# Column strips for the last groups of a mixture-of-experts router, with early vector work in another order

### Which function is being tuned?

```python
logits = (x @ wt.T + repeat(g @ wg.T, s)) / 2.0
scores = softmax(logits)
topk_w, topk_idx = top_k(scores, 2); topk_w /= topk_w.sum(-1) + 1e-20
y_all = einsum(leaky(x @ w_gate[e]) * (x @ w_up[e]), w_down[e])
p = leaky(x @ sw_gate) * (x @ sw_up) @ sw_down
return x + (sum_k topk_w * y_sel) + p
```

### What was edited?

From the sixth group on (`STRIPS_AT = 5`), each of the four router products of a group writes its own strip of 32 PSUM partitions, with the router weight padded to 32 columns, instead of adding up in one. The eviction then takes 128 rows, and a product with a constant selection matrix (128 x 8) takes the place of the transposes: it adds the strips and turns them. The squares of groups six to eight all go to ScalarE, three of eight stay on VectorE. The low half of the shared up weight is put one group earlier on VectorE, the high half of x ahead of the first measure on ScalarE, and the scales of twelve weight chunks after the sixth shared block.

```diff
+COLS = P // KH
+STRIPS_AT = 5
-        lt = gs_t[0:NE, :].rearrange("p (b t) -> p b t", b=2)
+        lt_all = gs_t[:, :].rearrange("p (b t) -> p b t", b=2)
+        wt_sb = scr[:, 2048:2048 + KH * COLS].rearrange("p (k e) -> p k e", k=KH)
...
-            for j in range(1, NG, 2):
+            for n, j in enumerate((1, 3, 5, 6, 7)):
                 act.wait_ge(xt_in[order[j]], 16)
                 A(dump[0], x_router(order[j]), ACT.Square, ...)
...
+            x_high(0)
             measure(gu(0))
-            x_high(0)
             measure(dn(0))
...
             for j, g in enumerate(order):
-                if j % 2 == 0:
+                if j in (0, 2, 4):
                     V.scalar_tensor_tensor(dump[1], x_router(g), 1.0, x_router(g), ...)
...
-                V.tensor_scalar(lt[:, j % 2, :], ps_lt[j % 2][0:NE, :], bias_sb[:, g:g + 1], 0.5,
+                rows = NE if j < STRIPS_AT else P
+                V.tensor_scalar(lt_all[0:rows, j % 2, :], ps_lt[j % 2][0:rows, :], bias_sb[0:rows, g:g + 1], 0.5,
                                 ALU.add, ALU.mult).then_inc(lt_ok, 1)
...
-                if j == 5:
+                if j == 4:
                     chunk_low(SU)
...
                     if s == KS + 1:
+                        chunk_scales(FIRST_E, FIRST_SUM, 3)
                         hot_tiles(0)
...
                     slots()
-                    chunk_scales(FIRST_E, FIRST_SUM, 3)
...
-                    last = nc.tensor.transpose(ps_log[:, c * NE:(c + 1) * NE], lt[:, j % 2, t * P:(t + 1) * P],
-                                               ident[0:NE, 0:NE])
+                    if j < STRIPS_AT:
+                        last = nc.tensor.transpose(ps_log[:, c * NE:(c + 1) * NE], lt_all[0:NE, j % 2, t * P:(t + 1) * P],
+                                                   ident[0:NE, 0:NE])
+                    else:
+                        last = mm(ps_log[:, c * NE:(c + 1) * NE], lt_all[:, j % 2, t * P:(t + 1) * P],
+                                  cst[:, C_SEL:C_SEL + NE], start=True, stop=True)
...
-                    last = mm(ps_lt[j % 2][0:NE, :], wt_sb[:, k, :], x_router(g)[:, k * GT:(k + 1) * GT],
-                              start=k == 0, stop=k == KH - 1)
+                    xk = x_router(g)[:, k * GT:(k + 1) * GT]
+                    if j < STRIPS_AT:
+                        last = mm(ps_lt[j % 2][0:NE, :], wt_sb[:, k, 0:NE], xk, start=k == 0, stop=k == KH - 1)
+                    else:
+                        last = mm(ps_lt[j % 2][k * COLS:(k + 1) * COLS, :], wt_sb[:, k, :], xk, start=True, stop=True,
+                                  tile_position=(0, k * COLS))
...
+    c[:, C_SEL:C_SEL + NE] = np.arange(P)[:, None] % COLS == np.arange(NE)[None, :]
```

More of the change, by code:

```diff
@@ L91, in split_count @@
     return n + 1
-C_ID, C_TRI, C_IOTA, C_REV, C_SCAN, C_TOK, C_W = 0, 128, 256, 384, 392, 648, 680
+C_ID, C_TRI, C_IOTA, C_REV, C_SCAN, C_TOK, C_SEL, C_W = 0, 128, 256, 384, 392, 648, 680, 688
 def moe_kernel(nc, x, xT, wtT, wgT, condT, w_gate, w_up, w_down, sw_gate, sw_up, sw_down, consts, out):
@@ L149, in moe_kernel @@
         ones = sb("ones", [P, P], BF16)
-        wt_sb = sb("wt_sb", [P, KH, NE])
         wg_sb = sb("wg_sb", [G, NE])
         cond_sb = sb("cond_sb", [G, NG])
-        bias_sb = sb("bias_sb", [NE, NG])
+        bias_sb = sb("bias_sb", [P, NG])
         pos = sb("pos", [P, TOPK, NC], I32)
@@ L624, in high @@
                     A(hi, v, C, scale=scale[:, n:n + 1]).then_inc(hi_ok, 1)
-            for j in range(1, NG, 2):
+            for n, j in enumerate((1, 3, 5, 6, 7)):
                 act.wait_ge(xt_in[order[j]], 16)
-                if j > 1:
-                    act.wait_ge(xsq_act, j // 2)
+                if n:
+                    act.wait_ge(xsq_act, n)
                 A(dump[0], x_router(order[j]), ACT.Square, accum_out=x_squares[:, j:j + 1]).then_inc(xsq_act, 1)
@@ L813, in x_scale @@
             def x_scale():
-                dve.wait_ge(xsq_act, NG // 2)
-                dve.wait_ge(xsq_dve, NG // 2)
+                dve.wait_ge(xsq_act, 5)
+                dve.wait_ge(xsq_dve, 3)
                 V.tensor_reduce(squares[:, X:X + 1], x_squares[:, :], AX.X, ALU.add).then_inc(xsum_ok, 1)
@@ L832, in _ @@
                     dve.wait_ge(bias_mm, 1)
-                    V.tensor_copy(bias_sb[:, :], ps_bias[0:NE, 0:NG]).then_inc(bias_ok, 1)
+                    then(V.memset(bias_sb[:, :], 0.0))
+                    V.tensor_copy(bias_sb[0:NE, :], ps_bias[0:NE, 0:NG]).then_inc(bias_ok, 1)
                     dve.wait_ge(bias_ok, 1)
@@ L1325 @@
     c[:, C_TOK:C_TOK + NC] = P * np.arange(NC)[None, :] + p[:, None] - T // 2
+    c[:, C_SEL:C_SEL + NE] = np.arange(P)[:, None] % COLS == np.arange(NE)[None, :]
     arrays = {
-        "x": x, "xT": lay(x.T), "wtT": lay(np.asarray(inputs[pre + "wt"]).T), "wgT": lay(np.asarray(inputs[pre + "wg"]).T),
+        "x": x, "xT": lay(x.T), "wtT": lay(np.pad(np.asarray(inputs[pre + "wt"]).T, ((0, 0), (0, COLS - NE)))), "wgT": lay(np.asarray(inputs[pre + "wg"]).T),
         "condT": lay(np.asarray(inputs["cond_64"]).T),
```

### What did one profiled run look like?

How to read it: one execution, slowest core, us unless ns; L and a number is a source line. 1 busy time by engine, 2 the same in 40 slices (tenths; PEclk the granted TensorE clock), 3 DMA queues, 4 the chain that set the end, 5 groups by cost and what they waited for, 6 DMA issues and landing times.

```text
span 586.1 us, 9625 instructions
## 1 busy us (share of the span) xinstructions
PE 568.5 (97%) x2594; PEld 280.3 (48%) x2594; DVE 412.4 (70%) x911; ACT 309.3 (53%) x595; POOL 172.5 (29%) x247
## 2 busy tenths in 40 slices
PE   5899999999999999999999999999999999999997
PEld 1224746556473444444434444444444465655646
DVE  2588788777887676667566666666664278797976
ACT  2667858243535676677676666666655221122220
POOL 0000000000344233323233322333200388776850
PEclk9999999999999999999999999999999999999999
DMA  8999949835638999999999999999993677989792
GB/s 284 401 385 377 334 144 323 286 109 181 229 83 186 245 264 252 262 260 263 228 251 247 259 210 232 247 233 261 237 203 100 231 235 232 369 314 349 239 328 82
DMA packets 176545, 145.86 MB, mean 249 GB/s; under 512 B 119728, under 2 KB 136112, under 8 KB 176496
## 3 DMA queue, kind: packets, MB, share of 16 engines
q1 hardware_dynamic: 165696, 109.85, 70.1%
q0 software_dynamic: 10800, 35.40, 20.3%
HBM read 89.24 MB, written 28.05 MB: 200 GB/s over the span
## 4 chain that ended last, share of the span: by engine, by line
PE 49%; DMA 14%; DVE 13%; SPq 9%; POOL 6%; ACT 5%; issue 4%; DVEq 0%; POOLq 0%; ACTq 0%
PE bank L1248 16%; PE bank L1182 14%; PE bank L1264 9%; PE bank L1197 6%; POOL wexp L575 5%; DMA htx<-in_xT 3%; SPq L448 3%; SPq L441 3%; PE bank L1161 2%; DMA wexp<-in_xT 2%; DVE wexp L806 2%; DMA htx<-in_w_up 2%; DMA htx<-gs_t 2%; DMA area<-in_w_up 1%; DVE gs_t L976 1%
## 5 line engine op out<-in xcount | busy, mean ns | idle before, releaser
L1264 PE MATMUL bank<-wexp,htx 128*128 x426 | 103.3, 379 | 2.9 <-issue 1.8
L1248 PE MATMUL bank<-wexp,xb 128*128 x432 | 99.0, 379 | 0.7 <-issue 0.7
L1248 PE MATMUL bank<-wexp,area 128*128 x420 | 96.4, 379 | 0.0
L1182 PE MATMUL bank<-xb,swgu 128*128 128x512 f16 x384 | 83.7, 379 | 0.4 <-DVE xb L853 0.4
L536 POOL COPY idx_e<-slot_tok 128x1 int32<-128x1 int32 x71 | 14.8, 209 | 235.1 <-DVE xb L988 119.4
L1182 PE MATMUL bank<-htx,swgu 128*128 128x512 f16 x384 | 83.7, 379 | 0.0
L540 POOL DMA_INDIRECT area<-in_x,idx_e x71 | 72.4, 1019 | 13.9 <-POOL idx_e L536 10.8
L575 POOL DMA_INDIRECT wexp<-slot_rows,idx_c x64 | 70.6, 1104 | 18.4 <-issue 11.6
L1264 PEld LDWEIGHTS bank<-wexp,htx 128*128 128x128 f16 x426 | 41.0, 98 | 55.1 <-issue 7.1
L1248 PEld LDWEIGHTS bank<-wexp,xb 128*128 128x128 f16 x432 | 41.7, 98 | 53.1 <-issue 4.0
L1248 PEld LDWEIGHTS bank<-wexp,area 128*128 128x128 f16 x420 | 40.8, 98 | 50.0 <-issue 1.5
(11 more groups left out here) (157 smaller groups left out, 687.4 us busy)
## 6 DMA issues: line engine op xcount, KB each, us to landing
slot_rows<-area SPq DMA_DIRECT2D x71, 256.0 KB, 3.6
htx<-in_xT SPq DMA_DIRECT2D x5, 1024.0 KB, 10.2
wexp<-in_w_gate SPq DMA_DIRECT2D x9, 512.0 KB, 8.8
wexp<-in_w_up SPq DMA_DIRECT2D x9, 512.0 KB, 9.6
area<-in_w_down SPq DMA_DIRECT2D x9, 512.0 KB, 5.8
wexp<-in_xT SPq DMA_DIRECT2D x4, 1024.0 KB, 13.9
acc<-in_xT SPq DMA_DIRECT2D x4, 1024.0 KB, 9.2
acc<-in_x SPq DMA_DIRECT2D x4, 1024.0 KB, 5.8
```

The source lines that it names most:

```text
L1182: last = mm(ps[b][:, :], swgu[:, which, wp, k, m * P:(m + 1) * P], xhl[:, xp, k, :], start=n == 0, stop=n == 3 * KH - 1)
L1248: last = mm(ps_gu[b][:, :], xts[b][:, xp * KH + k, :], w, start=n == 0, stop=n == 3 * KH - 1)
L1264: last = mm(ps_y[b][:, :], hts[:, b, hp * KM + m, :], w, start=n == 0, stop=n == 3 * KM - 1)
```

### How fast was the old version?

| what | value |
|---|---|
| median of three runs | 589.24 us (585.03 to 589.61) |
| profiled execution, its own time | 587.91 us |
| its span in the trace | 586.1 us |
| TensorE busy (PE) | 568.5 us, 97% of the span |
| VectorE busy (DVE) | 412.4 us, 70% |
| ScalarE busy (ACT) | 309.3 us, 53% |
| granted TensorE clock | 0.999 |
| DMA queue q1 | 109.85 MB, 70.1% of 16 engines |

### Faster or slower?

Change in run time: +0.75%.

The changed kernel is slower: 594.62 us (median of 20 runs, 589.71 to 598.10) against 589.25 us of the kernel before (20 runs, 585.03 to 593.35); ratio 1.0075, 95% interval 1.005 to 1.010.

The account below looks back on a forecast made before the run. TensorE was taken to bound the kernel once the shared experts' products begin, after a start waiting for the router. Gate and up starting 1.8 us earlier gave 589.24 - 1.8 = 587.4 us, stated as 587.2, range 583.2 to 590.2.

Parts of the forecast that it names:

- The gain that was forecast: Whole kernel: from 589.24 us to 587.2 us, resting on gate and up starting 1.8 us earlier.
- forecast start of 39.9 us: Gate and up on TensorE: starts near 39.9 us, 1.8 us earlier than the 41.66 us of before.
- The sum: TensorE from about 34.5 us: three selections and one strip product (3 x 1.5 + 0.9), done near 39.9 us.
- 34.5 in the sum: TensorE, end of the router: selection for group six begins from about 34.5 us.
- the last square of x: ScalarE: last two groups squared at 1.91 us each behind the high half, scale of x starting near 35.4 us.
- the 31.38 that the prediction took: ScalarE: the high half ends at 31.38 us; squares queue behind it, and VectorE's split can begin then.
- the forecast 1.8: Start of gate and up 1.8 us earlier, taken off the total: 589.24 - 1.8 gives 587.4 us.
- the 1.5 us given: Selection on TensorE: eight passes, some 1.5 us a group, from 188 ns for the nearest weight load.
- if later stages hand that on: Condition on the total: the change earns what it takes off the start of gate and up, if later stages keep it.
- The prediction's way to the other side: Router strips run one after another: selection costs 1.1 us more per group, start some 3.3 us later, 592.5 us; no own chance.
- the likeliest of the three chances: Whole kernel: within 1% 0.88, against faster by over 1% 0.08 and slower by over 1% 0.04.
- the upper bound of 590.2: Whole kernel: top of the forecast range 583.2 to 590.2 us around 587.2; times of before spread over 4.6 us.

Follow-up runs that it names:

- fillers: The changed kernel plus two unused fp32 products of 8 x 512 on TensorE behind the strips of the sixth and of the seventh group; 590.84 us against 590.28, ratio 1.0003.

### Why was the prediction wrong?

The main cause of the measured 1.0075 is two costs, a fall of TensorE's clock behind the strips and a shift of buffer addresses, with which the loads run slower. Taking away the first took 0.72% off the ratio, the second 0.65%, and each of them as the second to go about 0.5%; these ratios have intervals of 0.25 to 0.45% to each side, so the two steps of 0.5%, taken singly, are not clear of noise. The gain that was forecast, 2 us of 589.25, is 0.3%.

**The clock.** The prediction said that four strips side by side take about 0.9 us instead of 3.60 and that gate and up would start 1.8 us earlier. The first half held: 1.06 us. The step that failed is the one behind it, where the selections, the last strips and gate and up were summed at the durations of an engine at full clock. The faster strips left TensorE waiting 1.05 and 1.52 us for evictions by VectorE; at 36 us its granted clock fell from 1.00 to 0.50 and stayed there until after 48 us. A selection then took 1.87 us instead of 1.06, the last strips 1.94 instead of 1.06, and gate and up to the first down product 23.62 us instead of 20.74. In the trace gate and up missed its forecast start of 39.9 us by 3.9: the three selections and the last strips took 7.1 us in place of 5.4, and the first selection began at 36.73 us in place of 34.5. That later beginning is not the strips' doing: TensorE was 3.03 us late ahead of the first strip, 1.70 of them by an earlier fall of the clock, at 19 to 22 us, that only two of ten traces have. The sum had no such term, and whether the change causes it is open. Two runs show the cause. With four more router-sized products on TensorE in the gaps, and nothing else changed, the ratio to before went from 1.0075 to 1.0003; in its trace the clock stayed at 1.00 and the steps of the sum came out as forecast or shorter, the first selection at 34.66 us (34.5 in the sum) and the last square of x done at 35.46 (35.4); selections and last strips took 4.0 us (5.4). And the kernel before with three quarters of the last three groups' router products left out, that is with 8.1 us less work, became slower, 1.0043 (interval 1.0007 to 1.0079), with the same fall (0.58 and then 0.50) and a loss of 2.63 us at the first down product. The Trainium skill, page "TensorE: Matmul & The Clock Gate", section "What's actually happening", puts it so: "the default state is throttled, and activity releases the throttle"; the granted clock of these traces, 1.00 with a busy TensorE and 0.50 behind the gaps, agrees, but for one stretch: with fillers and old addresses it fell to 0.50 although TensorE had been busy 1.97 and 2.00 of 2.00 us.

**The addresses.** The prediction put the new layout at nothing: it took every arrival from the trace of before. But the padded router weight moved into scratch space and the constants grew, so that every buffer declared behind them shifted by 96 bytes (128 out, 32 in). The loads between 18 and 34 us fell from 400 to 387 GB/s. Putting the addresses back with unused bytes restored 402 GB/s and brought the changed kernel from 1.0075 to 1.0010 (interval 0.9967 to 1.0054), with the clock still falling. Shifting the kernel before by 32 bytes, with no other edit, gave 386 GB/s and 1.0090; the kernel before with the whole new layout gave 387 GB/s and 1.0056.

That the addresses cost time is shown; on what path the changed kernel pays is not. The lower rate of that stretch is worth about 0.5 us (an estimate: 13 of 400 GB/s over 16 us). In the kernel before with the new layout the price reached the start by a load of expert weights: ScalarE waited for it until 39.76 instead of 38.11 us, and gate and up started 1.65 us later; in the changed kernel that wait is out of the way. The high half of the shared weights ended at 33.10 us there, but at 31.57, as good as the 31.38 that the prediction took, with the fillers and the same addresses. And the kernel with the new order but all groups routed as before had the new addresses too and measured 1.0010 (interval 0.9982 to 1.0039), less than the layout alone, though the intervals overlap. Nor is the rule of the addresses known: the two shifts tried, 32 bytes one way and 96 the other, are the same modulo 128.

**What held.** With the fillers and the old addresses together (mean clock of the runs 0.991 to 1.000, as in the kernel before beside it) the kernel was faster than before, 0.9955 (interval 0.9920 to 0.9991), 2.1 us between the medians; the mechanism of the forecast was there. That 2.1 us is so near the forecast 1.8 is luck in part: in its trace gate and up started 2.72 us earlier than before (38.94), and 0.96 of them were left at the experts. The selection was even cheaper than the 1.5 us given, 1.06 us at full clock, so that with the fillers, at the new addresses, gate and up started at 38.6 us instead of 39.9. About half of this lead of 3.0 us was gone before the experts, with waits for VectorE of 0.61 and 1.25 us where the kernel before waited 0.73; the prediction had left that open with "if later stages hand that on".

**The rival named.** The prediction's way to the other side, strips one after another with each group at its 3.60 us, did not happen. The time did end on that side, but through the clock and the addresses. It stayed within 1% of before, the likeliest of the three chances, and still lies above the upper bound of 590.2, which was drawn as if only the moved work counted.

The new order of squares, split and high half was not the main loss: alone, with all groups routed as before, it gave 1.0010 (interval 0.9982 to 1.0039) in spite of the new addresses; and strips without the new order gave 1.0086 (interval 1.0047 to 1.0125), with the same fall.

### What carries over to other kernels?

A product made shorter in front of a wait is not a gain until the engine's clock is read behind that wait: look for windows in which TensorE will be idle, and price what follows at half clock, from rows. Read where two traces first part before their difference is put down to a change: here 3.03 us of it lay ahead of the first changed product of the router. In a kernel whose buffers are laid one behind the other, an edit that changes the size of an early buffer moves all later ones; compare the rate of the loads in the same stretch of both traces before other reasons are looked for, and put the old addresses back to see what is left.

### What did the runs show of the hardware?

- Four fp32 products in four column strips took 1.06 us where the four with accumulation took 3.60, a factor of 3.4. The Trainium skill, page "TensorE: Matmul & The Clock Gate", section "Why this matters for your kernels", gives 2.38 for three strips; the trace agrees with strips that run side by side.
- Waits of 1.05 and 1.52 us with short work between them were followed by a fall of the clock. In the run with fillers and old addresses TensorE was busy 1.97 and 2.00 of 2.00 us at 34 to 38 us, with strips, fillers and selections, and the clock still fell to 0.81 in the next window and then to 0.50. A wait for x of 1.74 us ahead of the router's third group was followed by a fall in the changed kernel, waits of 2.06 and 2.17 us at that place in two other runs were not. What exactly brings it down is not settled by these runs.
- A fp32 selection product of 8 columns with a 128 x 128 stationary tile took 0.13 us a pass at full clock (1.06 for eight), less than the 188 ns that the nearest rows gave for a weight load, and 0.23 at half (1.87 for eight).
- With buffers moved by 32 bytes per partition plain loads ran at 386 GB/s instead of 400, and by 96 bytes the other way at 387; between 18 and 34 us all six kernels with moved buffers lie at 386 or 387, all four with the old addresses at 400 to 402.
